# Four Swin layers in one kernel: layer 0's image statistics in two parts, its phases interleaved like the others', the group loop turned

## What was changed

- The image statistics of layer 0 are taken in two parts: part 0 is the first three images of the group, part 1 the last image. Each part runs the same chain (sums, average matmul, squares, average matmul, variance, power, scale), cut into pieces (`image_sums`, `image_squares`, `image_var`, `image_scale`, and `average_of` and `image_rstd` on the other engines) that are put into static steps of the phases around them. For the second norm, part 0 goes into the attention's step 31 and the MLP's first step, part 1 into the MLP's steps 1 to 3. For the first norm of the next group, part 0 goes into steps 28 to 30 of layer 3's MLP, part 1 into steps 31 to 33.
- Layer 0 uses the interleaved joints as the other layers do. The eight filler matmuls around the average matmuls, and those of the first steps of layer 0's phases, fall away inside the loop.
- The loop over groups is turned: `fill` runs the first group's statistics (all four images at once, with the fillers) and attention steps -2 and -1 ahead of the loop; in the loop, those two steps belong to the next group and are interleaved with the end of layer 3's MLP. In the last turn they work on a group that doesn't exist, and their results are not used.
- Layer 3's MLP loop ends two steps earlier, those steps being static now. `Gs` moves from `room` to `QT`, `G2` within `room`; `irstd` and `ivar` are new small tiles.

```diff
         def all_layers(eng, layer, g):
             of_before = mlp_before = None
             for l in range(LAYERS):
-                base, attend, mlp, norm = layer(l)
+                base, attend, mlp, enter, _, clear = layer(l, g)
                 of = held_steps(eng, base)
-                if l == 0:
-                    for i in range(-2, 4):
-                        of(attend, i)
-                else:
-                    mlp_into_attention(of_before, mlp_before, of, attend)
+                if l > 0:
+                    enter()
+                    clear()
+                    mlp_into_attention(of_before, mlp_before, of, attend)
+                else:
+                    clear()
+                for i in range(4):
+                    of(attend, i)
                 rolled_steps(eng, base, attend)
-                if l == 0:
-                    for i in range(NQ - 2, NQ + 3):
-                        of(attend, i)
-                    norm(1)
-                    for i in range(-2, 4):
-                        of(mlp, i)
-                else:
-                    attention_into_mlp(of, attend, of, mlp)
-                rolled_steps(eng, base, mlp)
+                attention_into_mlp(of, attend, of, mlp)
+                rolled_steps(eng, base, mlp, NQ - 2 if l < LAYERS - 1 else NQ - 4)
                 of_before, mlp_before = of, mlp
-            for i in range(NQ - 2, NQ + 3):
+            for i in (NQ - 4, NQ - 3):
                 of_before(mlp_before, i)
+            base, attend, _, enter, _, _ = layer(0, eng.snap(g + 1))
+            enter()
+            mlp_into_attention(of_before, mlp_before, held_steps(eng, base), attend)
+
+        def images_of(part):
+            return (slice(0, IMGS - 1), slice(IMGS - 1, IMGS), slice(0, IMGS))[part]
...
+# VectorE
+                def image_sums(group, k, part):
+                    of, means, _, _, _ = image_views(part)
+                    done = FIRST // QUAD if part == 0 else NQ
+                    if k:
+                        dve.wait_ge(a_mv, base + done)
+                    else:
+                        dve.wait_ge(x_mv, group * NQ + done)
+                    dve.reduce_sum(isum[:, of], means, axis=AX.X).then_inc(s_avg, 1)
+                def image_squares(group, k, part):
+                    dve.wait_ge(s_avg, at + 2)
+                    dve.tensor_copy(imean[:, of], ps[0:PAIR, norm_bank(k, part), of]).then_inc(s_chain, 1)
+                    dve.tensor_tensor(dev, means, imb, ALU.subtract).then_inc(s_chain, 1)
+                    dve.tensor_tensor(vpe[:, pairs], vpe[:, pairs], vpe[:, pairs], ALU.mult).then_inc(s_chain, 1)
+                    dve.tensor_tensor(vpe[:, pairs], vpe[:, pairs], mv[:, pairs, 1], ALU.add).then_inc(s_chain, 1)
+                    dve.reduce_sum(isum[:, of], dev, axis=AX.X).then_inc(s_avg, 1)
...
+# VectorE, in the MLP's static steps
+                    if l == 0 and i.static:
+                        if i.index == -2:
+                            image_scale(g, 1, 0)
+                        if i.index == 1:
+                            image_sums(g, 1, 1)
+                        if i.index == 2:
+                            image_squares(g, 1, 1)
+                        if i.index == 3:
+                            image_var(g, 1, 1)
+                    if last_layer and i.static:
+                        if i.index == NQ - 4:
+                            image_sums(g + 1, 0, 0)
+                        if i.index == NQ - 3:
+                            image_squares(g + 1, 0, 0)
+                        if i.index == NQ - 2:
+                            image_var(g + 1, 0, 0)
...
+                    if l == 0 and i.static and i.index == 3:
+                        image_scale(g, 1, 1)
+                    if last_layer and i.static:
+                        if i.index == NQ - 2:
+                            image_scale(g + 1, 0, 0)
+                        if i.index == NQ - 1:
+                            image_sums(g + 1, 0, 1)
+                        if i.index == NQ:
+                            image_squares(g + 1, 0, 1)
+                        if i.index == NQ + 1:
+                            image_var(g + 1, 0, 1)
+                            image_scale(g + 1, 0, 1)
...
+# TensorE, in the MLP's static steps
+                    if l == 0 and i.static and i.index in (1, 2):
+                        average_of(g, 1, 1, i.index - 1)
+                    if l == LAYERS - 1 and i.static and i.index in (NQ - 4, NQ - 3):
+                        average_of(g + 1, 0, 0, i.index - (NQ - 4))
+                    if l == LAYERS - 1 and i.static and i.index in (NQ, NQ + 1):
+                        average_of(g + 1, 0, 1, i.index - NQ)
```

More of the change, by code:

```diff
@@ L32 @@
 HALF = 54
-SQUARES = 2 * QUAD * PAIR
-SUMS = SQUARES + 3 * QUAD * PAIR
+SQUARES = 4 * QUAD * PAIR
+SHIFTS = (3 * 12 + 4) * N
+FIRST = 3 * PAIRS_IMG
 GRP = 32
@@ L130, in build @@
         imean = sb("imean", [PAIR, IMGS])
+        ivar = sb("ivar", [PAIR, IMGS])
+        irstd = sb("irstd", [PAIR, IMGS])
         ident = sb("ident", [P, P])
@@ L265, in held_steps, with rolled_steps @@
             return step
-        def rolled_steps(eng, base, body):
-            first, last, unroll = 4, NQ - 2, 2
+        def rolled_steps(eng, base, body, last=NQ - 2):
+            first, unroll = 4, 2
             pbase = eng.snap(base * QUAD)
@@ L288, in mlp_into_attention @@
             of_mlp(mlp, NQ + 1)
-            for i in range(4):
-                of_att(attend, i)
         def attention_into_mlp(of_att, attend, of_mlp, mlp):
@@ L304, in attention_into_mlp, with fill, all_layers @@
                 of_mlp(mlp, i)
-        def all_layers(eng, layer):
+        def fill(eng, layer):
+            base, attend, _, enter, norm, _ = layer(0, 0)
+            enter()
+            norm()
+            for i in (-2, -1):
+                held_steps(eng, base)(attend, i)
+        def all_layers(eng, layer, g):
             of_before = mlp_before = None
             for l in range(LAYERS):
-                base, attend, mlp, norm = layer(l)
+                base, attend, mlp, enter, _, clear = layer(l, g)
@@ L331, in early, with norm_bank @@
+        def norm_bank(k, part):
+            return X_BANK if k == 1 and part == 0 else O_BANK
         def early(l, i):
-            return l > 0 and i.static and i.index < 0
+            return i.static and i.index < 0
         def turned_at(l, i):
@@ L559, in _ @@
                 pool.dma_start(stage(l)[ROW2:ROW2 + N, :], stage(l)[0:N, :]).then_inc(s_bsec, 16)
[L560 to L583, removed]
-                        stand(pool)
[L585 to L590, removed]
-                            stand(pool)
[L592 to L642, removed]
@@ new lines, in layer, with image_rstd, norm, mean_count @@
+            def layer(l, g):
+                xb = 0 if isinstance(g, int) else pool.snap((g % 2) * NP, min_val=0, max_val=NP)
+                base = 0 if isinstance(g, int) else pool.snap(g * LAYER_QUADS + l * NQ)
+                def image_rstd(group, k, part):
+                    of = images_of(part)
+                    pool.wait_ge(s_nm, norm_index(group, k, part) + 1)
+                    pool.tensor_tensor(irstd[:, of], ivar[:, of], neghalf[:, of], ALU.pow).then_inc(s_pow, 1)
+                def norm():
+                    image_rstd(0, 0, 2)
+                    pool.wait_ge(s_pow, 1)
+                    pool.sem_inc(s_pow, 1)
+                def mean_count(first):
+                    count = g * NQ + first.index // QUAD + 1
+                    return count if first.static else pool.snap(count)
+                def token_rstd(first, phase):
+                    count = (g * RSTD_PHASES + phase) * NQ
+                    count = count + first.index // QUAD if first.static else pool.snap(count + first.index // QUAD)
+                    four = bass.ds(first.index, QUAD)
+                    pool.tensor_tensor(rstd[:, four], mv[:, four, 1], eps[:, :], ALU.add).then_inc(s_ve, 1)
+                    pool.wait_ge(s_ve, count + 1)
+                    stand(pool)
+                    pool.tensor_tensor(rstd[:, four], rstd[:, four], neghalf[:, :], ALU.pow).then_inc(s_rstd, 1)
+                    if l == LAYERS - 1:
+                        minus = mean_count(first)
+                        pool.tensor_tensor(nmr[:, four], mv[:, four, 0], negone[:, :], ALU.mult).then_inc(l_neg, 1)
+                        pool.wait_ge(s_rstd, count + 1)
+                        pool.wait_ge(l_neg, minus)
+                        stand(pool)
+                        pool.tensor_tensor(nmr[:, four], nmr[:, four], rstd[:, four], ALU.mult).then_inc(l_nmr, 1)
+                wait = waits(pool)
+                n = HEADS[l] * N
+                def masked(quad, j, s):
+                    if s == 0:
+                        loaded = (g * NQ + quad.index - j % 2 + 2) * 16
```

(123 more changed lines are left out.)

892 lines of the change are left out of this document (429 added, 463 removed).

## What the kernel has to compute

```python
def _layernorm_hwc(x, scale, bias):          # layer 0, both norms
    mean = jnp.mean(x, axis=(1, 2, 3), keepdims=True)
    var = jnp.var(x, axis=(1, 2, 3), keepdims=True)
    return (x - mean) * jax.lax.rsqrt(var + EPS) * scale + bias

def _ln(x, w, b):                             # layers 1 to 3, token by token
    m = x.mean(-1, keepdims=True)
    v = ((x - m) ** 2).mean(-1, keepdims=True)
    return (x - m) * jax.lax.rsqrt(v + 1e-05) * w + b

# every layer: 7x7 windows of the image shifted by 3, 12 heads (layer 3: 4)
shortcut = x
xw = window_partition(roll(norm1(x), -3))
attn = softmax(q * scale @ k.T + bias + mask)
x = shortcut + roll(window_reverse(attn @ v @ proj_w + proj_b), 3)
x = x + gelu(norm2(x) @ w1 + b1) @ w2 + b2    # layer 3: a third norm behind the gelu
```

## Baseline

| | |
|---|---|
| time, median of 3 | 8522.53 us |
| profiled execution | 8519.52 us, span 8517.4 us |
| TensorE busy | 7998.7 us (94%) |
| VectorE busy | 6092.7 us (72%) |
| ScalarE busy | 5147.7 us (60%) |
| GpSimd busy | 5399.7 us (63%) |
| chain that ended last | TensorE 71%, VectorE 10%, issue 9%, ScalarE 3% |
| filler matmuls (L819) on that chain | 2% |

### Profiler output for the unedited kernel

How to read it: one execution, slowest core, us unless ns; L and a number is a source line. 1 busy time by engine, 2 the same in 40 slices (tenths; PEclk the granted TensorE clock), 3 DMA queues, 4 the chain that set the end, 5 groups by cost and what they waited for, 6 DMA issues and landing times.

```text
span 8517.4 us, 316110 instructions
## 1 busy us (share of the span) xinstructions
PE 7998.7 (94%) x111420; PEld 5982.3 (70%) x111420; DVE 6092.7 (72%) x18216; ACT 5147.7 (60%) x9120; POOL 5399.7 (63%) x6723
## 2 busy tenths in 40 slices
PE   3999999999999999999999999999999999999997
PEld 1777777777777777777767777777776677777766
DVE  4777767767776776776777677776686767777666
ACT  1755747646674664755767476574576647567456
POOL 6865646556785665655778465564677756556566
PEclk9999999999999999999999999999999999999998
DMA  2100010000011011000001101000100110000001
GB/s 42 22 13 10 15 27 15 10 12 13 10 21 31 13 20 22 15 6 16 9 15 21 27 16 27 15 15 4 20 4 19 24 22 15 7 13 14 6 19 23
DMA packets 596906, 142.14 MB, mean 17 GB/s; under 512 B 595660, under 2 KB 596256, under 8 KB 596471
## 3 DMA queue, kind: packets, MB, share of 16 engines
q1 hardware_dynamic: 574102, 131.41, 7.8%
q10 hardware_dynamic: 16865, 3.97, 0.3%
q0 software_dynamic: 5504, 1.21, 0.1%
HBM read 31.68 MB, written 19.27 MB: 6 GB/s over the span
## 4 chain that ended last, share of the span: by engine, by line
PE 71%; DVE 10%; issue 9%; ACT 3%; DVEq 2%; POOL 2%; ACTq 1%; POOLq 0%; DMA 0%
PE ps L876 12%; PE ps L932 11%; PE ps L838 8%; PE ps L864 7%; PE ps L948 7%; PE ps L977 7%; PE ps L883 5%; PE ps L901 4%; PE ps L911 3%; ACT PT L743 3%; DVE bst L995 2%; PE ps L819 2%; PE ps L920 2%; DVE xn L1114 2%; PE ps L962 2%
## 5 line engine op out<-in xcount | busy, mean ns | idle before, releaser
L618 POOL TENSOR_TENSOR S<-S,mx 113x588 f32<-113x588 f32 (+1 forms) x2048 | 2065.4, 1009 | 1543.8 <-DVE mx L1156 1539.4
L743 ACT ACTIVATE PT<-ps 98x588 f32<-98x588 f32 (+1 forms) x2048 | 1182.5, 577 | 1218.6 <-PE ps L932 1211.3
L1154 DVE TENSOR_TENSOR S<-ps,bias 113x588 f32<-113x588 f32 (+1 forms) x1536 | 963.4, 627 | 863.7 <-PE ps L864 863.7
L876 PEld LDWEIGHTS ps<-Vbd,PT 98*49 98x49 f32 x40960 | 1107.5, 125 | 658.6 <-issue 634.7
L876 PE MATMUL ps<-Vbd,PT 98*49 98x18 f32 (+1 forms) x40960 | 1321.4, 201 | 165.8 <-ACT PT L743 125.9
L1156 DVE TENSOR_REDUCE mx<-S 113x12 f32<-113x588 f32 (+1 forms) x2048 | 1359.6, 664 | 70.6
L932 PEld LDWEIGHTS ps<-ident,S 113*98 113x98 f32 x10240 | 1033.9, 128 | 477.6 <-issue 388.9
L932 PE MATMUL ps<-ident,S 113*98 113x113 f32 x10240 | 1338.7, 261 | 7.8 <-ACT S L725 4.6
L725 ACT ACTIVATE S<-S 113x588 f32<-113x588 f32 (+1 forms) x2048 | 1239.9, 605 | 63.1 <-POOL S L618 61.3
L948 PEld LDWEIGHTS ps<-w,G 128*98 128x98 f32 x12288 | 1149.8, 167 | 160.2 <-issue 86.3
L948 PE MATMUL ps<-w,G 128*98 128x96 f32 (+1 forms) x12288 | 1151.5, 250 | 2.7 <-DVE x L1221 2.4
(11 more groups left out here) (104 smaller groups left out, 10891.0 us busy)
## 6 DMA issues: line engine op xcount, KB each, us to landing
Vbd<-Vd SPq DMA_DIRECT2D x1536, 41.3 KB
Vbd<-Vd SPq DMA_DIRECT2D x512, 38.3 KB
mask<-L_conv_mask_matrix_dram SPq DMA_DIRECT2D x256, 37.5 KB
x<-x_dram SPq DMA_DIRECT2D x48, 84.0 KB
out_dram<-x SPq DMA_DIRECT2D x48, 84.0 KB
x<-x_dram SPq DMA_DIRECT2D x228, 10.5 KB
out_dram<-x SPq DMA_DIRECT2D x228, 10.5 KB
out_dram<-x SPq DMA_DIRECT2D x180, 18.4 KB
```

The source lines that it names most:

```text
L618: pool.tensor_tensor(v, v, m, ALU.subtract).then_inc(a_sub, 1)
L743: act.activation(PT[:, (s + 3) % 4, 0:blocks, :, :].rearrange("p (b t) w n -> p b (t w) n", b=banks), PTps[:, PT_BANK[l] - 3:PT_BANK[l] - ...
L876: last = pe.matmul(Ops[ROW2 * w:ROW2 * w + N, p, b, :].rearrange("p (a n) -> p a n", a=2), PT[:, p, b, w, :], v, start=True, stop=True)
L1154: dve.tensor_tensor(dst, scores, b, ALU.add).then_inc(a_bi, 1)
```

## Forecast, written ahead of the run

TensorE was taken to bound the kernel almost everywhere. Net gains of 19 x 3 = 57 us at group joints and 11 x 4 = 43 at inner ones, less 8 to 15 at the end, made about 88: 8435 us, range 8405 to 8475.

## Measured

Run time stayed within half a per cent, down by 0.23%.

The changed kernel takes 8503.91 us (median of 20 runs, 8498.92 to 8513.62), the kernel before 8524.85 us (20 runs); the ratio is 0.9977, with a 95% interval of 0.9970 to 0.9984. That is faster, clear of noise, but 21 us where 88 were forecast, and outside the range of 8405 to 8475 us.

The account below looks back on a forecast made before the run.

Parts of the forecast that it names:

- the two estimates: Image statistics split in two on VectorE: 4 us of them would show at a group joint, 3 us at an inner joint.
- What was at stake: TensorE's idle time and filler at layer 0's joints: up to 23 us at three group joints, some 13.7 at four inner ones.
- The end: After the last group, two attention steps for a group that isn't there, ahead of the last stores: 8 to 15 us more.
- The rival in the prediction: Half chains wait for late average matmuls, stalling attention or MLP some 7 us, 16 times: 112 us, about 8545 us; slower 0.03.
- a tail: The 8 to 15 us expected at the very end, which the rival's time of about 8545 us also included.

## Looking back

### Why the prediction was wrong

Two kinds of joint are meant below. A group joint is where layer 3's MLP of one group meets layer 0's attention of the next, three times; an inner joint is where layer 0's attention meets its MLP, four times. Half a chain is the image statistics of one part, for one norm; the loop runs 16 of them.

**The main cause: the image statistics, in order on VectorE in the midst of the interleaved phases, cost 102 us where the prediction gave them 24.** With the statistics left out inside the loop the kernel took 8402.05 us against 8503.91 with them. The prediction gave back 4 us per group joint and 3 us per inner joint. The runs gave 10.4 and 10.1, and 11.9 us at the end. That step failed: the two estimates rested on a few small operations and a wait for GpSimd's power (for which VectorE waited 11.6 us in all, eight times), and no term stood for the engines that wait behind VectorE. VectorE has nine or ten operations in one half (the prediction counted seven or eight), of 0.15 to 1.8 us each and 2.6 us together in the trace, while a half cost 6.4 us; the copy behind the power, for which the prediction named 1.4 us, takes 0.18 to 0.25. The places where others wait are the larger price. Scale and shift of the next group stood behind a full MLP step, and TensorE idled 4.8 us for its first transposes, 19.3 us in four places. For the sums of squares it idled 17.8 us in eight places inside the loop. Taking the next group's first statistics two steps earlier, with the same operations (and two more MLP steps static), brought 8469.24 us, and taking the squares between attention and MLP earlier as well brought 8457.65. So 46 of the 102 us went by placement; how the rest divides is not shown, and 9.7 of the 102 are in doubt (see the end of this section).

**What was at stake was read rightly as a whole, in part by luck.** The prediction counted idle time and filler at the joints and compared them with joints already interleaved: 23 us at each group joint, 13.7 at each inner one, 124 us in all, of which some 8399 us would be left. Without the statistics the kernel took 8402. The split was less good: 15.6 us at each group joint (124.3 to 108.7) and 15.1 at each inner one (80.2 to 65.1). That is 107 us of the 114.5 between the two traces. The group joints gave less than forecast and the inner ones more, and 7 us came from stretches that the prediction did not count.

**Left out: the turn of the loop.** The prediction took an interleaved joint inside a group as the model for the joint between groups. That one also holds the loop's branch, with 3.3 us until VectorE's next instruction, and the clearing of the output bank behind it. Without the statistics TensorE still idled 2.1 and 3.6 us at those two points. With two groups per turn of the loop, joints without a turn took 118.4 and 117.1 us, against 119.0 in the changed kernel and 122.0 where that same run turned. So 2 to 5 us a joint are shown for the turn, depending on what one compares. The Trainium skill ("Runtime: NRT & Kernel Launch", section "Instruction fetch mechanics") says that a taken branch whose target is outside the fetched window stalls the engine until the target is fetched. The 3.3 us between branch and next instruction agree with that, though no run here tells fetch from other work of the sequencer.

**Left out: the clock.** With the fillers that the change removed, TensorE had stayed at 2.4 GHz through the inner joint (granted clock 1.00). In the changed kernel a single wait of 2.6 us in the inner joint is followed by 13.8 us at a mean grant of 0.55, nearly all at 1.2 GHz, and TensorE's work there without filler takes 61.6 us where it takes 57.0 without the statistics (68.2 less 6.6; 61.9 less 5.0). With fillers sized to the waits the stretch at 1.2 GHz was gone or short and the joint fell by 3.5 us, the group joint by 1.2, the kernel to 8489.87 us. So the clock carries some 14 us of the 102 by the kernel's time, and 17.6 by the seven joints of the trace; the size is rough, as layer 3's attention took 10.9 us more in that run, for an unknown reason. In the inner joint it is a consequence of the wait: without the statistics, and with no filler added, the granted clock is 1.00 there. The Trainium skill ("TensorE: Matmul & The Clock Gate", section "HAM oscillation — how this bites in real kernels") prices the throttled time at half its length. For the 12.4 us here (twice 0.45 of 13.8) that is an estimate of 6.2 us, and the trace has 4.6 us more of work.

**The end: right size, wrong reason.** The prediction gave 8 to 15 us to the first attention steps of a group that doesn't exist. The end did grow by 11.6 us. With those steps still run and only the statistics left out, it took 86.8 us against 87.2 before the change: those steps are free there, and the statistics made the whole of it. As these 11.9 us are part of the 102, the miss of the forecast is the other 90 us, where 24 were given.

**The rival in the prediction came near in size, by luck; its waits ran the other way.** It said that the half chains wait on VectorE for average matmuls that TensorE reaches a step late, at 7 us for each of 16 halves, and it was given 3 chances in 100. 102 us over 16 halves are 6.4. But in the trace of the changed kernel VectorE waited for an average matmul only twice. These waited around the tile of the sums (engine and line, us, times; the first row is the average matmuls, waiting for VectorE's sums, the other two are VectorE, waiting for the averages):

```profile
PE ps L862: 29.2, 9
DVE ivar L1164: 3.4, 1
DVE imean L1145: 0.7, 1
```

VectorE's two waits, and 11.4 us of the 29.2, lie in the statistics of the first group, ahead of the loop. Inside the loop it is TensorE that stands, 17.8 us for VectorE's sums of squares and 19.3 us, through ScalarE, for its scale and shift. The rival's time of 8545 us was too high, because it took the 112 us off a gain from which 24 had been taken for the same thing and added a tail that was part of it too.

Not settled: what is left of the split between waiting and clock at the group joint, and why 20 MLP quads of layer 0 take 96.1 us in the changed kernel and 93.6 both before and without the statistics, at the same TensorE work (90.4 us). That is 9.7 of the 102 us, and the statistics are not shown to be its cause: with two groups per turn of the loop and all statistics in place, these quads took 96.2 and 96.0 us in the first copy of the code and 93.6 and 93.7 in the second.

### What to carry to other kernels

A serial chain that is cut up and put between the steps of a pipeline costs what its consumers wait for, not what its pieces last; count for each piece whether its result is needed in the same step, and place it ahead of that; two steps brought 35 us here. Filler matmuls that leave a joint take the clock's cover with them, so a short wait that was harmless behind filler can cost twice. When a joint is modelled on another one, list what this one holds besides, such as the turn of a loop.

### What the runs showed of the hardware

- TensorE fell to 1.2 GHz after a wait of 2.6 us in a stretch that was otherwise busy, and stayed there for some 12.4 us (twice 0.45 of 13.8) although it was busy all the time (13.73 of 13.80 us). With that wait replaced by three of 0.5 to 0.7 us it still fell, for some 6.8 us.
- A filler matmul of 392 float32 columns against 128x128 took 0.70 us at the full clock: seven took 4.9 us in one piece.
- Filler has to fit the idle time that it fills: with fourteen fillers (9.5 us) ahead of the first transposes, where TensorE idled 4.8 us, and the other places filled in the same measure, the kernel lost 15 us against the changed one; with about half as many it gained 14.
- The same MLP code ran 20 quads of layer 0 in 93.6 us or in 95.8 to 96.2, at the same TensorE work and a granted clock of 1.00. In a kernel with two copies of a group's code, layer 0's quads took the longer time in the first copy and the shorter in the second, and layer 1's (93.7 and 96.1 us) the reverse. Layer 1's MLP also went the other way than layer 0's with the change, from 95.7 to 93.6 us, and gave 8 us back.
